# DLRM tower on eight cores: zero-padded context rows, a moved copy, and a transposed second top layer

## The edit

The context and its weights are padded with zero rows from 16 to 128 partitions, and row 16 of the context is one. The last block's z2 copy on ScalarE waits until VectorE has written the low parts; `g_hi_ready` comes from the high part alone. `g_block` now follows the second context product, and one z1 product (`mlp1(3, 0)`) moves behind z3's products. In the second top layer h1 is the stationary operand and W_top2's 256 columns move, so that the batch is on partitions; its bias is a product of the context's row of ones with a new input, `top_rows`, put ahead of the wait for z3. One VectorE operation takes the maximum with 0, multiplies by W_top3's row and accumulates y along the row; y leaves as one element per partition. `top_rows` (256 KB) is loaded on SyncE's queue behind W_top2, and the padded weights grow from 32 to 256 KB.

```diff
-        mlp2_ps = [bank[:, 0:B] for bank in (a_end[0], quad_ps)]
-        y_ps = g_bank[0:1, 0:B]
+        mlp2_ps = a_end[0][0:B, 0:N2]
...
-            sp.wait_ge(mlp_stored, M1 + M2 + 1)
-            sp.dma_start(out, y_sb).then_inc(out_written, 16)
+            sp.wait_ge(l0_summed, len(UNITS))
+            sp.dma_start(products_all[:, 4, 0:2 * N2], top_rows).then_inc(mlp_loaded, 16)
+
+            sp.wait_ge(y_ready, 1)
+            sp.dma_start(out.rearrange("o b -> b o"), y_sb).then_inc(out_written, 16)
...
+            dve.wait_ge(mlp_ready, M1 + 1)
+            nc.vector.scalar_tensor_tensor(h2, mlp2_ps, 0.0, wt3_rows, ALU.max, ALU.mult, accum_out=y_sb
+                                           ).then_inc(y_ready, 1)
...
-            pe.wait_ge(mlp_loaded, 16 * 4)
+            pe.wait_ge(mlp_loaded, 16 * 5)
             pe.wait_ge(z1_biased, 1)
             g_staged(BLOCKS - 1)
-            for mt in range(M1):
-                if mt == 1:
-                    g_block(BLOCKS - 1)
-                    pe.wait_ge(vector_added, sum(NDF))
-                elif mt == 3:
-                    pe.wait_ge(staged_ready, staged_before(BLOCKS))
-                nc.tensor.matmul(mlp1_ps[mt], wt1c_sb[:, 128 * mt:128 * (mt + 1)], ctx_sb, start=True, stop=False)
-                mlp1(mt, 0)
+            context(0)
+            mlp1(0, 0)
+            pe.wait_ge(vector_added, sum(NDF))
+            context(1)
+            g_block(BLOCKS - 1)
+            mlp1(1, 0)
+            context(2)
+            mlp1(2, 0)
+            pe.wait_ge(staged_ready, staged_before(BLOCKS))
+            context(3)
...
             mm.then_inc(z3_split_ready, 1)
-            for mt in range(M1 - 1):
+            mlp1(M1 - 1, 0)
+            pe.wait_ge(z2_stored, 1)
+            for mt in range(M1 - 2):
                 mlp1(mt, 1)
 
             pe.wait_ge(z3_halved, 1)
             nc.tensor.matmul(z3_ps, z3_sb, halves, start=True, stop=True).then_inc(z3_ready, 1)
+            mlp1(M1 - 2, 1)
             mlp1(M1 - 1, 1)
+
+            nc.tensor.matmul(mlp2_ps, ctx_sb, bt2_rows, start=True, stop=False)
             pe.wait_ge(z3_stored, 1)
             for mt in range(M1):
                 mlp1(mt, 2).then_inc(mlp_ready, 1)
-            for mt in range(M2):
-                for kt in range(M1):
-                    if mt == 0:
-                        pe.wait_ge(mlp_stored, kt + 1)
-                    mm = nc.tensor.matmul(mlp2_ps[mt], wt2_sb[:, kt, 128 * mt:128 * (mt + 1)], h1[:, kt, :],
-                                          start=(kt == 0), stop=(kt == M1 - 1))
-                mm.then_inc(mlp_ready, 1)
-            for kt in range(M2):
-                pe.wait_ge(mlp_stored, M1 + kt + 1)
-                mm = nc.tensor.matmul(y_ps, wt3_sb[:, kt:kt + 1], h2[:, kt, :], start=(kt == 0), stop=(kt == M2 - 1))
+            for kt in range(M1):
+                pe.wait_ge(mlp_stored, kt + 1)
+                mm = nc.tensor.matmul(mlp2_ps, h1[:, kt, :], wt2_sb[:, kt, :], start=False, stop=(kt == M1 - 1))
             mm.then_inc(mlp_ready, 1)
...
-                nc.scalar.copy(g_split[:, :, 0, cols], g[:, 0:FIELDS, :])
-                nc.scalar.copy(z[:, 1, cols], g[:, FIELDS, :]).then_inc(g_hi_ready, 1)
+                high = nc.scalar.copy(g_split[:, :, 0, cols], g[:, 0:FIELDS, :])
+                if q == BLOCKS - 1:
+
+                    high.then_inc(g_hi_ready, 1)
+                    act.wait_ge(g_lo_ready, BLOCKS + 1)
+                    nc.scalar.copy(z[:, 1, cols], g[:, FIELDS, :]).then_inc(z2_stored, 1)
+                else:
+                    nc.scalar.copy(z[:, 1, cols], g[:, FIELDS, :]).then_inc(g_hi_ready, 1)
```

More of the change, by code:

```diff
@@ L75 @@
 C_BT1 = C_HALVES + B
-C_BT2, C_WT3, C_OWN = C_BT1 + M1, C_BT1 + M1 + M2, C_BT1 + M1 + 2 * M2
+C_OWN = C_BT1 + M1
 C_ALL = C_OWN + BLK_B
@@ L157, in build @@
 def build(nc, picks0, picks1, tables, x_pairs, w0, w1, w2, consts_in, b1_row, ctx_in, wt1, wt1c, wt2,
-          out):
+          top_rows, out):
     with ExitStack() as stack:
@@ L180, in build @@
         own = consts[:, C_OWN:C_ALL]
-        bt1_sb, bt2_sb, wt3_sb = consts[:, C_BT1:C_BT2], consts[:, C_BT2:C_WT3], consts[:, C_WT3:C_OWN]
+        bt1_sb = consts[:, C_BT1:C_OWN]
         turns, plain = sb("turns", [TK, FIELDS + QT - 1, SPT], F32R), sb("plain", [TK, FIELDS + 1, SPT], F32R)
@@ L222, in build @@
         wt2_sb = shifted[:, ends[0]:ends[1]].rearrange("p (k n) -> p k n", k=M1)
-        wt1c_sb, ctx_sb = shifted[0:CTX, ends[1]:ends[2]], shifted[0:CTX, ends[2]:ends[3]]
+        wt1c_sb, ctx_sb = shifted[:, ends[1]:ends[2]], shifted[:, ends[2]:ends[3]]
         z3_sb = products_all[:, 0, 0:H]
         h1 = products_all[:, 1, 0:M1 * B].rearrange("p (m b) -> p m b", m=M1)
-        h2 = products_all[:, 2, 0:M2 * B].rearrange("p (m b) -> p m b", m=M2)
-        y_sb = products_all[0:1, 3, 0:B]
+        h2, y_sb = products_all[0:B, 2, 0:N2], products_all[0:B, 3, 0:1]
+        bt2_rows, wt3_rows = products_all[:, 4, 0:N2], products_all[0:B, 4, N2:2 * N2]
         quad_ps, g_bank, common_ps = ps("quad_ps"), ps("g_bank"), ps("common_ps")
@@ L272, in build @@
         x2t_ready, g_ready = sem("x2t_ready"), sem("g_ready")
-        g_hi_ready, g_lo_ready = sem("g_hi_ready"), sem("g_lo_ready")
+        g_hi_ready, g_lo_ready, z2_stored = sem("g_hi_ready"), sem("g_lo_ready"), sem("z2_stored")
         w2_hi_ready, w2_lo_ready = sem("w2_hi_ready"), [sem(f"w2_lo_ready{part}") for part in range(len(W2_PARTS) - 1)]
@@ L277, in build @@
         mlp_ready, mlp_stored = sem("mlp_ready"), sem("mlp_stored")
-        out_written = sem("out_written")
+        y_ready, out_written = sem("y_ready"), sem("out_written")
         block = stack.enter_context(nc.Block())
@@ L751, in mlp1, with context @@
                                         start=False, stop=(k == 2))
-            pe.wait_ge(mlp_loaded, 16 * 4)
+            def context(mt):
+                nc.tensor.matmul(mlp1_ps[mt], wt1c_sb[:, 128 * mt:128 * (mt + 1)], ctx_sb, start=True, stop=False)
+            pe.wait_ge(mlp_loaded, 16 * 5)
             pe.wait_ge(z1_biased, 1)
             g_staged(BLOCKS - 1)
-            for mt in range(M1):
-                if mt == 1:
-                    g_block(BLOCKS - 1)
-                    pe.wait_ge(vector_added, sum(NDF))
-                elif mt == 3:
-                    pe.wait_ge(staged_ready, staged_before(BLOCKS))
-                nc.tensor.matmul(mlp1_ps[mt], wt1c_sb[:, 128 * mt:128 * (mt + 1)], ctx_sb, start=True, stop=False)
-                mlp1(mt, 0)
+            context(0)
[8 more added lines that the diff above has]
+            context(3)
             for part in range(len(W2_PARTS) - 1):
@@ L903, in _ @@
                                      ).then_inc(mlp_stored, 1)
[L904 to L909, removed]
 def kernel(**inputs):
@@ L957 @@
     consts[:, C_HALVES:C_BT1] = p % B == np.arange(B)
-    consts[:, C_BT1:C_BT2] = a["b_top1"].reshape(M1, 128).T
-    consts[:, C_BT2:C_WT3] = a["b_top2"].reshape(M2, 128).T
-    consts[:, C_WT3:C_OWN] = a["W_top3"].reshape(M2, 128).T
+    consts[:, C_BT1:C_OWN] = a["b_top1"].reshape(M1, 128).T
     consts[:, C_OWN:C_ALL] = p % BLK_B == np.arange(BLK_B)
+    wt1c = np.zeros((128, N1), np.float32)
+    wt1c[:CTX] = a["W_top1"][3 * 128:]
+    top_rows = np.zeros((128, 2 * N2), np.float32)
+    top_rows[CTX, :N2] = a["b_top2"]
+    top_rows[:, N2:] = a["W_top3"][:, 0]
     shared = {
@@ L965 @@
         "b1_row": a["L0_rec_b1"][None, :],
-        "wt1": a["W_top1"][:3 * 128].reshape(3, 128, N1).transpose(1, 0, 2), "wt1c": a["W_top1"][3 * 128:],
+        "wt1": a["W_top1"][:3 * 128].reshape(3, 128, N1).transpose(1, 0, 2), "wt1c": wt1c, "top_rows": top_rows,
         "wt2": a["W_top2"].reshape(M1, 128, N2).transpose(1, 0, 2),
@@ L973 @@
         picks0, picks1 = picks_of(a["ids"][rows].T)
-        own = {"picks0": picks0, "picks1": picks1, "ctx_in": a["dense_ctx"][rows].T}
+        ctx = np.zeros((128, B), np.float32)
+        ctx[:CTX] = a["dense_ctx"][rows].T
+        ctx[CTX] = 1.0
+        own = {"picks0": picks0, "picks1": picks1, "ctx_in": ctx}
         in_maps.append(shared | {f"{name}_dram": np.ascontiguousarray(v) for name, v in own.items()})
```

## What the kernel has to compute

```python
e = stack([tbl_f[ids[:, f]] for f in range(39)], axis=1)        # (512, 39, 16)
Xi, res = e, []
for W, b in ((W0, b0), (W1, b1), (W2, b2)):                     # three CIN layers, 128 wide
    Wr = W.reshape(128, 39, Xi.shape[1])
    Xi = einsum('hjk,bjd,bkd->bhd', Wr, e, Xi) + b[None, :, None]
    res.append(Xi.sum(axis=2))                                  # z1, z2, z3: (512, 128) each
h = concatenate(res + [dense_ctx], axis=1)                      # (512, 400)
h = maximum(h @ W_top1 + b_top1, 0)                             # 400 -> 512
h = maximum(h @ W_top2 + b_top2, 0)                             # 512 -> 256
y = h @ W_top3                                                  # 256 -> 1
```

## Where the time went without the edit

| what | value |
|---|---|
| time, median of 3 runs | 122.92 us (122.26 to 125.27) |
| time of the profiled execution | 122.26 us |
| span of its slowest core (5) | 120.3 us |
| spans of the other cores | 114.3 to 119.2 us |
| TensorE busy on core 5 | 108.1 us, 90% |
| granted TensorE clock on core 5, 106 to 108, 108 to 110, 110 to 112 us | 0.72, 0.50, 0.92 |
| granted clock on the other cores while they run z3's products | 1.00 |
| z3's 39 products (L771), core 5 and core 0 | 6.21 and 4.88 us |
| last x2t on VectorE (L533), core 0 | 100.57 to 102.06 us |
| last high part of G on ScalarE (L859), z2's copy (L860), core 0 | 103.04 to 103.46, 103.35 to 103.52 us |
| last low parts of G on VectorE (L479), core 0 | 103.56 to 104.11 us, two operations |
| VectorE's sum of z3's halves, 128x256 from PSUM (L593) | 0.42 us |
| DMA, 84.2 to 87.2 and 87.2 to 90.2 us, core 5 | 304 and 147 GB/s |
| DMA, 90.2 us to the end, core 5 | 5 GB/s or less in each slice |

### Its profile

How to read it: one execution, slowest core, us unless ns; L and a number is a source line. 1 busy time by engine, 2 the same in 40 slices (tenths; PEclk the granted TensorE clock), 3 DMA queues, 4 the chain that set the end, 5 groups by cost and what they waited for, 6 DMA issues and landing times.

```text
span 120.3 us, 1608 instructions; the slowest of 8 cores (114.3 to 120.3 us)
## 1 busy us (share of the span) xinstructions
PE 108.1 (90%) x455; PEld 78.2 (65%) x455; DVE 74.9 (62%) x183; ACT 73.6 (61%) x247; POOL 77.6 (65%) x71
## 2 busy tenths in 40 slices
PE   0975989995999989998989998996999999999993
PEld 0414964643644665786868876884878668589981
DVE  2124323039969999985897589495989997710100
ACT  4101023449499909899688999867899987010051
POOL 1788787993916999997649869999649884000000
PEclk9998555999999999999999999999999999976999
DMA  2940597706617201892292000000830000000000
GB/s 32 204 136 9 167 375 193 176 3 175 168 41 197 94 3 10 312 380 26 62 298 114 5 0 0 3 0 0 304 147 0 5 0 0 0 0 0 0 0 0
DMA packets 7115, 10.94 MB, mean 91 GB/s; under 512 B 4199, under 2 KB 5076, under 8 KB 7107
## 3 DMA queue, kind: packets, MB, share of 16 engines
q1 hardware_dynamic: 6435, 10.69, 28.8%
q0 software_dynamic: 672, 0.16, 1.8%
HBM read 10.65 MB, written 0.19 MB: 90 GB/s over the span
## 4 chain that ended last, share of the span: by engine, by line
PE 60%; DVE 21%; issue 7%; DMA 5%; ACT 4%; another core or an unknown queue 1%; SPq 1%; DVEq 0%
PE a_ps L678 18%; PE d_ps L678 13%; PE quad_ps L659 10%; DVE parts L524 6%; DVE x2t L533 5%; DMA parts<-w_dram 5%; PE quad_ps L771 5%; DVE products_all L471 4%; PE g_bank L717 2%; PE a_ps L707 2%; DVE w_split L485 1%; PE d_ps L750 1%; DVE products_all L456 1%; ACT w_hi L801 1%; ACT parts L845 1%
## 5 line engine op out<-in xcount | busy, mean ns | idle before, releaser
L845 ACT ACTIVATE parts<-a_ps,xt 128x128 f32<-128x128 f32 x160 | 45.0, 407 | 7.9 <-PE a_ps L678 5.5
L313 POOL TENSOR_TENSOR parts<-parts 128x512 f32<-128x512 f32 x23 | 29.6, 1287 | 14.6 <-ACT parts L845 13.8
L524 DVE SCALAR_TENSOR_TENSOR parts<-d_ps,xt,parts 128x128 f32<-128x128 f32 x88 | 25.4, 342 | 5.3 <-PE d_ps L678 5.1
L659 PE MATMUL quad_ps<-products_all,w_sb 117*128 117x256 f32 (+1 forms) x70 | 17.6, 376 | 2.6 <-DVE products_all L471 2.4
L296 POOL DMA_INDIRECT emb<-tables_dram,rows x15 | 15.9, 1063 | 3.4 <-issue 3.1
L659 PEld LDWEIGHTS quad_ps<-products_all,w_sb 117*128 117x128 f32 x70 | 12.2, 217 | 8.1 <-issue 4.0
L678 PE MATMUL a_ps<-w_hi,x_hi 128*128 128x512 f32 x36 | 16.7, 463 | 0.0
L678 PE MATMUL a_ps<-w_hi,x_lo 128*128 128x512 f32 x36 | 14.4, 399 | 0.0
L678 PE MATMUL a_ps<-w_lo,x_hi 128*128 128x512 f32 x36 | 14.2, 395 | 0.0
L678 PE MATMUL a_ps<-w_sb,x_first 128*128 128x512 f32 x24 | 13.5, 676 | 0.5 <-issue 0.5
L313 POOL TENSOR_TENSOR left<-parts 128x512 f32<-128x512 f32 x8 | 11.9, 1484 | 1.0
(11 more groups left out here) (111 smaller groups left out, 163.0 us busy)
## 6 DMA issues: line engine op xcount, KB each, us to landing
w_sb<-w_dram SPq DMA_DIRECT2D x6, 512.0 KB, 6.5
shifted<-x_pairs SPq DMA_DIRECT2D x3, 819.0 KB
parts<-w_dram SPq DMA_DIRECT2D x1, 896.0 KB
w_sb<-w_dram SPq DMA_DIRECT2D x2, 448.0 KB, 6.7
w_sb<-w_dram SPq DMA_DIRECT2D x1, 768.0 KB
shifted<-wt_dram SPq DMA_DIRECT2D x1, 768.0 KB, 4.3
shifted<-wt_dram SPq DMA_DIRECT2D x1, 512.0 KB, 5.2
common<-x_pairs SPq DMA_DIRECT2D x3, 117.0 KB
```

What stands on the lines that cost most here:

```text
L313: nc.gpsimd.tensor_tensor(to, parts[:, q % 2, now, :], parts[:, q % 2, more, :], ALU.add).then_inc(pool_added, 1)
L524: nc.vector.scalar_tensor_tensor(now, d_ps[n % D_RING][:, H * at:H * (at + 1)], xt[:, q, j:j + 1], before, ALU.mult, ALU.add).then_inc(vec ...
L659: mm = nc.tensor.matmul(quad_ps[:, c0:c0 + wide], w0_sb[:, t, :], products_of(u)[:, t, :], start=(t == 0), stop=(t == QT - 1))
L845: last = nc.scalar.activation(to, a_ps[n % A_RING][:, H * at:H * (at + 1)], ACT.Copy, scale=xt[:, q, j:j + 1])
```

## A guess before measuring

One chain from the last block's G through z3's products and top layers to the store sets the end; 1.1 - 0.3 + 0.4 - 0.2, about 1.0 to 1.2 us off, gives 121.8 us, range 120.3 to 123.0.

## Timing with the edit

Run time went up by 2.5%.

The change made the kernel slower: 128.52 us median of 12 runs (124.14 to 131.15) against 122.26 us of 13 runs of the kernel before (120.38 to 126.78), a ratio of 1.025 with a 95% interval of 1.0151 to 1.0348. So it is slower by 1.5 to 3.5%. The profiled run took 125.33 us.

A forecast was written before the change was run, and what follows sets the result against it.

The forecast's parts named there:

- the last term of its sum: At the kernel's end: storing y as 64 single elements may cost 0.2 us more.
- its sentence on the other side: Strongest way to slower: lower clock strikes the slowest core in most executions, scattered store costs a microsecond: 123.6 us; over 2% slower 0.07.
- Ahead of z3: From the last x2t to z3's products: padding and one product moved out start z3 at about 103.8, gaining about 1.1 us.
- The bias product: Before the second top layer: two passes of 256 columns only partly fit TensorE's 0.32 us idle, costing about 0.3 us.
- The second layer: Second top layer to the store: eight passes, latency and a VectorE operation give 2.5 us against 2.94, gaining 0.4.
- The loads: Added loads of 0.5 MB follow transfers that ended by 90 us, ten before use; no cost in the sum.
- The clock: In z3's products: core 5's lower clock (6.21 against 4.88) strikes the slowest core in most executions; over 2% slower 0.07.

## Review

### Why the prediction was wrong

It forecast 121.8 us, a gain of about 1 us on every core, and the kernel became slower by a ratio of 1.025. The step that failed is the last term of its sum: that the store of 64 single elements "may cost 0.2 more". It cost 5.8 us more, which turned a gain of 0.94 us ahead of it into a loss.

**The main cause: the store of y.** The change leaves the result y with one element per partition and stores it as 64 elements of 4 bytes that share 256 bytes of memory. On core 0 the span ends 7.27 us after the issue of that store, against 1.45 us for the row of 256 bytes. With a store of this shape put into the kernel before, and nothing else changed, the stretch from issue to end became 7.52 us there too, and the time rose from 122.56 to 127.40 us (one run each, compared as for the ratio); with y turned back into a row and stored as one, the stretch fell to 1.52 us, and the rest of the change ran at 121.01 to 121.53 us on that chip. What makes it slow is that the elements lie together: with the elements 512 bytes apart in an internal tensor, SyncE's wait for the same 64 elements was 1.2 us in place of 6.3, and side by side in an internal tensor it was 5.6 to 12.5 us. Of the 5.8 us, the single elements alone account for 0.64 (2.09 us from issue to end when apart), the crowding for the rest. Why crowding costs that much is not shown; if the 64 writes went one after another, each would take about 0.08 us (an estimate: 6.3 less 1.2 us, over 64). The prediction had a slow store in its sentence on the other side, but put it at one microsecond, and no row of the kernel before shows a store of single elements, so no run shows the 0.2, and the runs showed 5.8 in its place.

The Trainium skill's page "DMA: Bandwidth & Descriptors", section "Specifications", says that a transfer under 512 bytes makes the DMA engine read, modify and write. By size alone that doesn't tell these stores apart: pieces of 4 bytes in separate places and pieces of 64 bytes both ended the wait in 1.2 us, and only 4-byte pieces close together took over 5. The measurements decide. The same page, in "Anatomy of one DMA", tells of GpSimd's path that the semaphore fires only once the last byte is confirmed in memory; the trace of this store, issued on SyncE's queue, fits that picture: its packets are over by 114.00 us and the wait ends at 119.4. What fills the time between, the trace does not show.

**Ahead of z3: right in mechanism and size.** The forecast was that padding the context to the rows of the other products, moving one product behind z3 and letting G's low parts go ahead of z2's copy would bring z3's start 1.1 us closer to the last x2t. It came 1.12 us closer (4.39 to 3.27 us from the start of the last x2t, on core 0). z3's first weights load at 102.26 us after 0.22 idle, behind the first of the two operations that write G's low parts (101.83 to 102.38 together), as forecast; the trace names no releaser for that wait.

**The bias product: mis-sized.** The product that puts the second layer's bias into PSUM was put at 0.3 us; the stretch from z3's bias on ScalarE to the second layer's first weights grew by 0.68. ScalarE starts on z3's bias at 108.15, and the products that need it load weights at 109.06, 0.91 later in place of 0.37. The prediction let the bias product fill part of TensorE's idle 0.32 us, but the change also moved a product of z2's share there: two such shares load at 107.89 and 108.11, and the bias product only at 108.48, so that its 0.58 us up to the next load fall almost whole on the path. Its 64-column stationary operand stands between products with 128 columns, and the next load of 128x128 weights starts only near the end of its 0.65 us. The second layer's first load, 64 columns again, starts 0.37 behind the start of the last pair of 128 columns (109.72), where like follows like after 0.22. The Trainium skill's page "TensorEngine Tiling (Array Packing)", section "Key Properties", says that a change of the tiling mode drains TensorE; these late loads would fit it, if a 64-column operand counts as such a change, which no run here shows. All of this is read from the trace; no run left the bias product out.

**The second layer: right.** The forecast was a gain of 0.4 us from W_top2's columns moving past h1. Eight passes of 256 columns and one VectorE operation take 2.44 us to the issue where the kernel before took 2.94, a gain of 0.5. The operation was put at 0.55 and takes 0.42, and the read of its accumulator ends 0.42 after its start.

**The loads: nothing shows against it.** The forecast was that the added 0.5 MB cost nothing. The last x2t starts at 99.0 to 102.7 us over the cores, against 98.3 to 103.2 before, and with the row store put back, which keeps these loads, core 0 is still 0.39 us ahead from there to the issue.

**The clock: not what was feared.** The rival forecast was that the lower clock of core 5 in z3's products would strike again. In the profiled run of the change all eight cores run them at a granted clock of 1.00, the 2.4 GHz level; core 5 loads z3's weights in 4.69 us, against 6.07 before, when its grant fell to 0.50, the 1.2 GHz level. This is why the slowest core's span grew by 3.2 us only (120.3 to 123.5), where core 0's stretch from the last x2t to the end grew by 4.88: core 5 before had lost 1.5 us of it to the clock (16.01 us from the last x2t to the issue, against 14.48). That the change has anything to do with the clock was not shown.

### What to carry to other kernels

A result that ends with one element per partition is not finished: count its store from the issue to the end of the span, and turn it into a row first. Here the turn cost 0.56 us (a product with an identity and a copy) and saved 5.8. A last transfer whose shape has no like in the profile has no price yet, and a forecast that contains one needs a range wide enough for that. Where products of different operand shapes alternate, padding or grouping them by shape can pay: here the next product started 0.36 us behind one of another shape, against 0.22 behind one of the same.

### What was not expected of the hardware

- 64 stores of 4 bytes into the same 256 bytes kept SyncE waiting 6.0 to 6.3 us in the change, 5.5 to 6.5 in the kernel before with that store; 512 bytes apart 1.2 us, 64 pieces of 64 bytes side by side 1.2 us, one row 0.8 to 0.9 us. How far apart 4-byte elements must lie, between 4 and 512 bytes, was not tried.
- The same store side by side in an internal tensor took 5.6 to 12.5 us, near twice as long on three of eight cores. Whether the same spread stands behind the wide range of the change's own times (124.14 to 131.15) is open.
- The packets of the slow store are over within half a microsecond (113.50 to 114.00), and with the elements 512 bytes apart they take as little (112.80 to 113.30), so the DMA rows of a profile don't show the cost; the wait of the queue that issued the store does.
- After a product with the same operand shape, TensorE loads the next weights while it runs (100.91, in a product of 100.56 to 101.34). After one with another shape it loads them only near its end (109.06, in a product of 108.49 to 109.14; in the kernel before 102.93, in a product of 102.25 to 103.01).
